# Splitting q and k on two engines, half a projection per unit, and another order in the front of a gated cross-attention kernel

**Profiler page.** How to read it: one execution, slowest core, us unless ns; L and a number is a source line. 1 busy time by engine, 2 the same in 40 slices (tenths; PEclk the granted TensorE clock), 3 DMA queues, 4 the chain that set the end, 5 groups by cost and what they waited for, 6 DMA issues and landing times.

```text
span 631.0 us, 10092 instructions
## 1 busy us (share of the span) xinstructions
PE 478.1 (76%) x3247; PEld 307.2 (49%) x3247; DVE 328.2 (52%) x936; ACT 200.9 (32%) x418; POOL 153.3 (24%) x173
## 2 busy tenths in 40 slices
PE   2728758867889679887888870097997989759998
PEld 1414434433654345544454550066775856346776
DVE  3263737356467655686556558025556565223333
ACT  1202024344333334344335400024443443113222
POOL 2153500260002700000000004743554345720000
PEclk9987759978999799999789985579999999869999
DMA  8157760043600218000600387355767856320001
GB/s 246 49 165 160 187 123 1 2 135 86 116 1 17 87 45 159 1 3 29 173 2 3 71 177 186 129 172 185 248 221 217 228 182 215 106 67 26 25 26 42
DMA packets 61300, 68.03 MB, mean 108 GB/s; under 512 B 6401, under 2 KB 56638, under 8 KB 61246
## 3 DMA queue, kind: packets, MB, share of 16 engines
q1 hardware_dynamic: 54423, 54.24, 32.6%
q0 software_dynamic: 4608, 12.59, 6.5%
q10 hardware_dynamic: 2218, 0.56, 0.4%
HBM read 40.20 MB, written 26.87 MB: 106 GB/s over the span
## 4 chain that ended last, share of the span: by engine, by line
PE 54%; DVE 15%; issue 11%; DMA 6%; SPq 5%; ACTq 4%; ACT 3%; DVEq 1%; another core or an unknown queue 1%
PE ps_pv L799 5%; DVE MX L1128 5%; PE ps_max L1000 5%; DMA QK<-MT 4%; PE ps_exp L781 4%; SPq L398 4%; PE ps_max L760 3%; PE ps_exp L943 3%; PE ps_max L958 3%; PE ps_a L971 3%; PE ps_d L1019 3%; PE ps_d L738 2%; PE ps_d L971 2%; PE ps_exp L988 2%; PE ps_d L695 2%
## 5 line engine op out<-in xcount | busy, mean ns | idle before, releaser
L1128 DVE TENSOR_REDUCE MX<-ps_max 128x1 f32<-128x384 f32 (+3 forms) x176 | 110.9, 640 | 99.5 <-PE ps_max L764 97.5
L614 ACT ACTIVATE PT<-ps_exp 128x512 f32<-128x512 f32 (+1 forms) x176 | 94.6, 560 | 163.1 <-PE ps_exp L786 152.7
L496 POOL DMA_INDIRECT xs_dram<-XS,POSI x48 | 47.1, 982 | 204.9 <-DVE POSI L1336 166.3
L781 PE MATMUL ps_exp<-QK 99*128 99x512 bf16 (+3 forms) x256 | 67.3, 316 | 22.4 <-DMA QK<-MT 22.4
L760 PE MATMUL ps_max<-QK 96*128 96x128 bf16 (+3 forms) x256 | 69.6, 324 | 8.8 <-DVE MX L1128 8.3
L467 POOL TENSOR_TENSOR Q<-Q,PARTS 128x512 f32<-128x512 f32 x16 | 18.5, 1157 | 154.2 <-ACT PARTS L549 152.6
L781 PEld LDWEIGHTS ps_exp<-QK 99*128 99x128 bf16 x256 | 22.9, 100 | 63.6 <-DMA QK<-MT 29.7
L799 PE MATMUL ps_pv<-PT,VA 128*32 128x128 f32 (+3 forms) x512 | 52.7, 478 | 0.0
L661 ACT ACTIVATE PT<-ps_max,B1T 64x128 f32<-64x128 f32 x93 | 34.0, 365 | 51.3 <-PE ps_max L958 27.7
L943 PE MATMUL ps_exp<-ident,Q 128*128 128x128 f32 x192 | 27.4, 287 | 28.6 <-DMA Q<-xs_dram 28.6
L764 PE MATMUL ps_max<-maskb,identb 128*128 128x128 bf16 x256 | 45.8, 231 | 0.0
(11 more groups left out here) (178 smaller groups left out, 806.7 us busy)
## 6 DMA issues: line engine op xcount, KB each, us to landing
QK<-parts_dram SPq DMA_DIRECT2D x48, 256.0 KB, 7.0
ys_dram<-PARTS SPq DMA_DIRECT2D x45, 256.0 KB
parts_dram<-PARTS SPq DMA_DIRECT2D x16, 384.0 KB, 2.5
Q<-xs_dram SPq DMA_DIRECT2D x24, 256.0 KB
X<-in_x_dram SPq DMA_DIRECT2D x4, 512.0 KB, 10.1
out_dram<-X SPq DMA_DIRECT2D x16, 128.0 KB, 1.7
XS<-in_ctx_dram SPq DMA_DIRECT2D x3, 512.0 KB, 4.4
QK<-in_L_ffn_q_w_dram SPq DMA_DIRECT2D x1, 1024.0 KB
```

What stands on the lines that cost most here:

```text
L496: nc.gpsimd.indirect_dma_start(out=xs_dram[s][:, :], out_offset=bass.IndirectOffsetOnAxis(ap=POSI[:, c:c + 1], axis=0), in_=XS[:, t, :], i ...
L614: nc.scalar.activation(PT[:, grp % 2, heads[0]:heads[-1] + 1, START[j]:START[j] + w], ps_exp[:, k % EXP_BANKS, 0:w * len(heads)].rearrange ...
L781: nc.tensor.matmul(ps_exp[:, k % EXP_BANKS, w * a:w * (a + 1)], k_of(b, HG * hg + h, ROWS_MAX, P * j, P * (j + 1)), q_of(b, HG * hg + h, R ...
L1128: nc.vector.tensor_reduce(MX[:, b % 2, hg, i, heads[0]:heads[-1] + 1], ps_max[:, k % MAX_BANKS, 0:w * len(heads)].rearrange("p (h s) -> p ...
```

**Timings so far.**

| | us |
|---|---|
| median of 3 runs | 633.11 |
| lowest, highest | 630.76, 635.38 |
| profiled execution, its own time | 632.93 |
| its span | 631.0 |
| PE busy, DVE busy, ACT busy, POOL busy | 478.1, 328.2, 200.9, 153.3 |
| first max unit, first exp unit | 67.07, 87.89 |
| first exp unit of batches 1, 2, 3 | 154.53, 235.98, 301.66 |
| last exp unit's scores | 355.35 |

**Computes.**

```python
x = x + tanh(g_xattn) * attn(ctx, layernorm(x))            # Wq, Wk, Wv, Wo; 16 heads, causal
q, k, v = fff(layernorm(x), tree) for each of three trees  # 4 levels, leaf MLP 256 -> 64 -> 256
x = x + tanh(g_ffn) * softmax(q @ k.T / 16) @ v
```

**Change tried.**

1. **Split shared.** POOL splits only halves 0 and 2. DVE's `evac_parts` for halves 1 and 3 writes the bf16 part first and then, in one `scalar_tensor_tensor`, the difference of the f32 value and that part; DVE's new `split` makes the other two parts with a copy and a subtraction, a unit later in the loop. The scale of q goes into `WQT` when that is evacuated. `parts_dve` counts DVE's halves, `parts_ready` POOL's.
2. **One piece per unit.** The transposes and projections of batch b + 2 and the output projection are issued one half in each of two units. x of batch b + 2 is transposed at 19 and 20 and no longer at 1; its `norm_in` on DVE moves from the batch's start to unit 16. ACT evacuates these one unit earlier than before. The banks of the two output halves change places.
3. **LEAD 18 to 20**, so `MINUS_AT` is two units earlier: 4, 15, 26, 37 and no longer 6, 17, 28, 39.
4. **Front.** The context of batch 0 is transposed first, ACT evacuates both its halves and both Wq and Wk; q and k of batch 0 come as soon as these are there. The bounce of batch 0 is cut by halves of the heads (24 DMAs of half the size), and the max units of the first 8 heads wait for the first half alone. q and k of batch 1 stand between max units 13 and 16, v of batch 1 after the last of the 20. `hold(12)` adds 12 matmuls without a use before the first max unit. DVE takes the statistics of batch 1 before it evacuates q of batch 0; those of batches 2 and 3 move into units 0 to 8 of batch 0. 16 small DMAs move from ACTq to POOL's queue, ahead of its first split.
5. **Later second norm of batch 0.** It starts at unit 27 of batch 1 and no longer at 16; its transposes and node scores are at units 0 and 2 of batch 2.

Constants and the order of the banks:

```diff
-LEAD = 18
+LEAD = 20
 LN_STEPS = 17
 ROUTE_STEPS = 9
-XT_AT, CT_AT, Q_AT, K_AT = 1, 18, 21, 24
+NORM_AT = 16
+CT_AT, XT_AT, Q_AT, K_AT = 17, 19, 22, 24
 V_AT, AOT_AT, O_AT = 7, 11, 13
-LN_AT, X2T_AT, NODE_AT = 16, 30, 34
+LN_AT, X2T_AT, NODE_AT = [None, 27, 16, 16], 30, 34
+X2T_LATE, NODE_LATE = 0, 2
 LN_PER_UNIT = 2
...
-        uses = [("a", ("w", 0)), ("d", ("w", 1)), ("a", ("w", 2)), ("d", ("w", 3)),
-                ("d", ("node", 0)), ("a", ("b1", 0))]
-        uses += front(0, ["xt", "ct", "q", "k", "v"]) + front(1, ["xt", "ct", "q", "k", "v"]) + [("a", ("m", 0))]
+        uses = front(0, ["ct"]) + [("a", ("w", 0)), ("d", ("w", 1))] + front(0, ["xt", "q", "k"]) + [("a", ("w", 2))]
+        uses += front(1, ["xt"]) + front(0, ["v"]) + [("d", ("w", 3)), ("d", ("node", 0)), ("a", ("b1", 0))]
+        uses += front(1, ["ct"]) + [("a", ("m", 0))] + front(1, ["q", "k", "v"])
...
+            if b == 2:
+                uses += scores(0)
...
             if ahead:
-                uses += front(ahead, ["ct", "q", "k"])
+                uses += front(ahead, ["ct", "xt", "q", "k"])
             uses += [("d", ("t", b, 1)), ("a", ("m", NG * b + 3))]
-            if b:
+            if b >= 2:
                 uses += scores(b - 1)
```

SP:

```diff
-            sp.dma_start(X[:, TB:2 * TB, :], xr[1]).then_inc(x_in[1], 16)
+                if n == 1:
+                    sp.dma_start(X[:, TB:2 * TB, :], xr[1]).then_inc(x_in[1], 16)
...
-                    sp.wait_ge(parts_ready, 4 * b + c + 1)
+                    sp.wait_ge(parts_dve if c % 2 else parts_ready, parts_done(b, c))
                     sp.dma_start(parts_dram[b, c // 2, :, P * (c % 2):P * (c % 2 + 1), :].rearrange("n p s -> p n s"),
-                                 PARTS[:, c, :, :]).then_inc(parts_out[c // 2], 16)
+                                 PARTS[:, c, :, :]).then_inc(parts_out[c // 2] if b else first_out[c % 2], 16)
...
+            def first_bounce_in():
+
+                for m in range(2):
+                    sp.wait_ge(first_out[m], 32)
+                    for s, used in enumerate((Q_PARTS, K_PARTS)):
+                        for g, n in enumerate(used):
+                            sp.dma_start(QK[g:ROWS:len(used), 0, s, H // 2 * S * m:H // 2 * S * (m + 1)].rearrange(
+                                "p (h s) -> p h s", h=H // 2),
+                                parts_dram[0, s, n, P * m:P * (m + 1), :].rearrange("(h p) s -> p h s", p=HD)
+                                ).then_inc(first_in[m], 16)
```

POOL:

```diff
+            def small(dst, src):
+                pool.dma_start(dst, src).then_inc(small_in, 16)
+
+            small(gates[:, 0:1], g_x.to_broadcast([P, 1]))
+            small(gates[:, 1:2], g_f.to_broadcast([P, 1]))
+            small(bvb[:, :], bv.rearrange("(a d) -> a d", a=1).to_broadcast([P, D]))
+            for s in range(SETS):
+                small(nbb[:, NODES * s:NODES * (s + 1)],
+                      trees[s][1].rearrange("(a d) -> a d", a=1).to_broadcast([P, NODES]))
+                pool.dma_start(RAWN[NODES * s:NODES * (s + 1), :], trees[s][0]).then_inc(node_in, 16)
+                for k in range(2):
+                    pool.dma_start(RAWB1[LEAVES * s:LEAVES * (s + 1), HID * k:HID * (k + 1)],
+                                   trees[s][3]).then_inc(node_in, 16)
+            small(bob[:, :], bo.rearrange("(a d) -> a d", a=1).to_broadcast([P, D]))
...
-                for c in range(4):
+                for c in (0, 2):
```

ACT (front and loop):

```diff
+            evac_ct(0)
+            evac_d(("ct", 0, 1), CT[:, 1, :], ps_d[:, :])
+            evac(("w", 0), WQT[:, :, :], wide[0], scale=HD ** -0.5)
+            evac_d(("w", 1), WKT[:, :, :], wide[1])
+            evac_xt(0)
+            evac_q(0)
+            evac_k(0)
+            evac(("w", 2), WVT[:, :, :], wide[0])
+            evac_xt(1)
+            evac(("b1", 0), B1T[:, :], ps_a[:, 0:SETS * LEAVES])
+            evac_ct(1)
             evac_minus_max(0)
             load_minus_max(0)
+            evac_q(1)
+            evac_k(1)
+            act.wait_ge(small_in, 16 * SMALLS)
+            nc.scalar.activation(tg[:, :], gates[:, :], ACT.Tanh).then_inc(tanh_done, 1)
...
-                            if NU * hg + u == XT_AT + 2:
+                            if NU * hg + u == CT_AT + 1:
+                                evac_ct(b + 2)
+                            if NU * hg + u == XT_AT + 1:
                                 evac_xt(b + 2)
-                            if NU * hg + u == CT_AT + 2:
-                                evac_ct(b + 2)
-                            if NU * hg + u == Q_AT + 2:
+                            if NU * hg + u == Q_AT + 1:
                                 evac_q(b + 2)
-                            if NU * hg + u == K_AT + 2:
+                            if NU * hg + u == K_AT + 1:
                                 evac_k(b + 2)
```

PE (max_unit, front and loop):

```diff
+                if b == 0 and n in (0, NU * NG // 2):
+                    pe.wait_ge(first_in[n // NU // 2], 16 * 12)
...
-            for b in range(2):
-                turn_x(b)
-                turn_ctx(b)
-                project_q(b)
-                project_k(b)
-                project_v(b)
+            turn_ctx(0)
+            turn_w(0)
+            turn_w(1)
+            turn_x(0)
+            project_q(0)
+            project_k(0)
+            turn_w(2)
+            turn_x(1)
+            project_v(0)
+            turn_w(3)
+            pe.wait_ge(node_in, 16 * 3 * SETS)
+            transposes(("node", 0), [RAWN[:, P * k:P * (k + 1)] for k in range(KT)])
+            transposes(("b1", 0), [RAWB1])
+            turn_ctx(1)
+            hold(12)
             for n in range(LEAD):
                 max_unit(0, n)
                 if n == NU + 2:
                     minus_max(0)
+                    project_q(1)
+                if n == NU + 4:
+                    project_k(1)
+            project_v(1)
...
+                    for half in range(2):
+                        if b and n == O_AT + half:
+                            project_o(b - 1, [half])
+                        if b + 2 < B:
+                            if n == CT_AT + half:
+                                turn_ctx(b + 2, [half])
+                            if n == XT_AT + half:
+                                turn_x(b + 2, [half])
+                            if n == Q_AT + half:
+                                project_q(b + 2, [half])
+                            if n == K_AT + half:
+                                project_k(b + 2, [half])
+                    if b == 2 and n == X2T_LATE:
+                        second_norm_pe(0)
+                    if b == 2 and n == NODE_LATE:
+                        node_scores_pe(0)
```

DVE (helpers, front and loop):

```diff
-                for dst in (Q32[:, c, :], PARTS[:, c, 0, :]):
-                    last = nc.vector.tensor_scalar(dst, ps_d[:, :], QSCALE[s], bias[:, s, 1:2], ALU.mult, ALU.add)
-                last.then_inc(d_free, 1)
+                link(nc.vector.tensor_scalar(PARTS[:, c, 0, :], ps_d[:, :], bias[:, s, 1:2], None, ALU.add))
+                nc.vector.scalar_tensor_tensor(out=Q32[:, c, :], in0=ps_d[:, :], scalar=bias[:, s, 1:2],
+                                               in1=PARTS[:, c, 0, :], op0=ALU.add, op1=ALU.subtract).then_inc(d_free, 1)
+
+            def split(what, c):
+                dve.wait_ge(d_free, turn[what] + 1)
+                link(nc.vector.tensor_copy(PARTS[:, c, 1, :], Q32[:, c, :]))
+                nc.vector.tensor_tensor(PARTS[:, c, 2, :], Q32[:, c, :], PARTS[:, c, 1, :],
+                                        ALU.subtract).then_inc(parts_dve, 1)
...
+                    ps, full, free = ((ps_a, a_full, a_free), (ps_d, d_full, d_free))[u]
...
+            evac_xt(0)
+            dve.wait_ge(x_in[1], 16)
+            for step in range(LN_STEPS):
+                row_stats(TB, 2 * TB, step)
+            evac_q(0)
+            split(("q", 0, 1), 1)
+            evac_k(0)
+            split(("k", 0, 1), 3)
+            norm_in(1)
+            evac_xt(1)
             dve.wait_ge(small_in, 16 * SMALLS)
-            evac(("w", 1), copy(WKT[:, :, :], wide))
+            evac_v(0)
             evac(("w", 3), copy(WOT[:, :, :], wide))
...
-            for b in range(1, B):
-                dve.wait_ge(x_in[b], 16)
-            for step in range(LN_STEPS):
...
-            evac_q(1)
-            evac_k(1)
-            evac_v(1)
             for k in range(LEAD):
                 maxima(k)
+                if k == NU + 3:
+                    evac_q(1)
+                if k == NU + 4:
+                    split(("q", 1, 1), 1)
+                if k == NU + 5:
+                    evac_k(1)
+                if k == NU + 6:
+                    split(("k", 1, 1), 3)
+            evac_v(1)
...
-                if b + 2 < B:
-                    norm_in(b + 2)
...
+                    for half in range(2):
+                        if b and k == O_AT + 1 + half:
+                            evac_back(b - 1, [half])
+                    if b == 0:
```

(56 more changed lines are left out.)

113 lines of the change are left out of this document (35 added, 78 removed).

**Outcome.** Faster: a run takes 6.6% less time than it did.

The changed kernel takes **589.5 us** (median, 588.5 to 594.4) against 631.9 of the kernel before in the same job: ratio 0.934, 95% interval 0.927 to 0.940. The forecast was 605 with a range of 592 to 621: the sign and the front were right, the gain of 42 us was forecast as 28, and the result lies 2.5 us under the range.

A forecast was written before the change was run, and what follows sets the result against it. PE, which every stage goes through in order, was taken as the bound: its work plus its queue's waits. From 632.9 us, 14.4 for the front and 14 for the loop gave 604.5, forecast as 605, range 592 to 621.

The forecast's parts named there:

- The front: Stretch before the first exp unit: that unit starts at 73.5 us against 87.89, a gain of 14.4 us.
- four milestones above: Front: q of batch 0 projected at 15.0 us, first max unit 45, maxima's DMAs 58, first exp unit 73.5.
- the rival of dear DMAs: Front: POOL's 16 small DMAs cost enough to lose its gain, at 2.2 us each; chance 0.06, 0.04 ending slower.
- The maxima's DMAs: Loop: PE's waits for the DMAs bringing a group's maxima, 14.8 us, lose 13 through LEAD 20.
- The projected halves: Loop: PE's waits for DVE's evacuation of a projected half, 8.7 us, lose 5.
- The output projection: Loop: PE's waits for DVE's evacuation of the output projection, 5.7 us, lose 1.
- DVE's added work: Loop: 11.7 us of added statistics and splits on DVE, of which 5 us show as a cost.
- The loop: Prediction's section on the four batches: sum of its terms -15.5 us, rounded to -14.
- a wait that goes is worth its length: PE's queue: a removed wait saves its own length if nothing else is late behind it.
- Wrong it would be if PE's clock falls in new places: Sign of being wrong: PE's clock, 0.62 in the front's last stretch and 0.91 to 0.97 in the loop, falls elsewhere.
- The first rival: Loop keeps its time as DVE is late instead: loop 0 to -4, front -14, 617 us; chance 0.18.
- The second: Rival: all 29.2 us of loop waits go, added work covered; loop -27, front -14, 592 us; chance 0.12.

The follow-up runs named there:

- the kernel with matmuls in the wait: Kernel before, LEAD 18, with 12 useless matmuls before the wait for the maxima's DMAs at the start of batches 1, 2 and 3: 627.7 us (0.993).
- the early maxima at LEAD 18: Kernel before, LEAD 18, with the maxima transposed and sent to their DMAs two units earlier, max units unmoved: 622.9 us (0.979).

**Why the prediction was right and wrong, step by step.**

- **The front** (-14.4): measured -12.6, and each of the four milestones above within 2 us. The path was right, PE's own work up to the first max unit. Two of its prices were low: the 12 matmuls took 4.06 and not 3, and the max units with batch 1's projections 29.2 and not 28.5. A third was far off and cost nothing: POOL's 16 DMAs were over by 14.2 and not 25.3, so the rival of dear DMAs never came near. The reads of batch 0, which I had made equal to PE, were not what PE waited for.
- **The maxima's DMAs** (-13): -12.0. **The projected halves** (-5): -5.8. **The output projection** (-1): -3.5. **Small waits** (0): -5.3. **DVE's added work** (+5): +7.1 at the max banks. **Two max units** (-1.5): -1.1. **PE's busy time** (0): -6.0. With the rounding (+1.5) that is the 12.6 us between the -14 of the forecast and the -26.6 measured.
- **Two of these agreements are luck.** The projected halves were to gain by the shared split; but that wait went with LEAD alone, POOL splitting all four halves, and with the last two steps of the split back on POOL it is 2.9 as in the changed kernel. And +7.1 at the max banks is a difference against a kernel with LEAD 18. Against the one with LEAD 20 alone it is +12.1 (1.1 to 13.2), and the other edits of the loop come out at +4.3 us together in the profiles (by the medians nearer to 0), where I had -5 - 1 + 5 = -1.
- **The failed step** is the price of the longer lead in *The loop*: 13 us of waits for the maxima's DMAs, and 1.5 for the two max units, 14.5 together. In the kernel before, LEAD 20 alone took 30.9 us off the loop in the profiles, 30.6 by the medians. By the waits of the two kernels 11.8 of it are the DMAs, 7.0 the projected halves, 5.0 the max banks, less 0.8 for the others; 7.9 are busy time of PE, of which the two units are 1.1. I had looked at one thing that LEAD moves, the place of the DMAs, and not at the max units and DVE's work on them, which moved too and gain 13.5 by themselves.
- **With it failed "a wait that goes is worth its length".** It took PE's work as fixed. Behind the waits at batch starts PE ran at the lower of its two clock levels, and keeping PE busy in three of them brought 7.0 us in the groups behind (the kernel with matmuls in the wait). How the 6.0 us of busy time divide over the waits that went is not shown.
- **"Wrong it would be if PE's clock falls in new places"** named the term with the sign turned round: it rose in old ones. The earlier trace rows showed 0.91 to 0.97 in the loop, a mean in which whole stretches at 0.50 were hidden; I hadn't looked at stretches of 5 us.
- **The first rival**, a loop that keeps its time, is refuted by the batches' lengths, though what it named, PE waiting at its banks for DVE, is there: 13.2 us. **The second**, all 29.2 us of waits gone and 592, came nearest, though not for its reason: 21.3 of the 29.2 went, and the added work was not covered.
- **POOL beside DVE**: the rule of the Trainium skill (SBUF — State Buffer, section Who interferes with whom) is that a VectorE instruction with two SBUF inputs and a GpSimd instruction that reads SBUF exclude each other. The trace agrees with it again, with 2.74 us for a subtraction of 0.69. It didn't decide: with the last two steps of all four halves on POOL the loop is 0.9 us longer.
- **The tail** was right to be left out of the argument and not in its length (276 forecast, 270.7 measured): profiles of the same code there differ by up to 9 us.

**What to carry to other kernels.**

Price a wait of TensorE twice, once as itself and once as the matmuls behind it at the lower clock, and look for the second in stretches of a few us, since a stage's mean hides it. But don't book the second price as won with the first: with the DMA waits gone and others in their place (the early maxima at LEAD 18) the clock was as low as before. A software pipeline's lead is worth a sweep by single units before anything is rebuilt: 18, 19, 20 and 21 gave 620, 601, 590 to 592 and 600 here, and with LEAD 20 alone the loop was no longer than with all that was rebuilt around it. When one constant moves two things, undo them one at a time: here neither alone gave half of what both did.

**What the runs showed of the hardware that I had not expected.**

A plain DMA issued on POOL's queue occupied POOL for 0.49 to 0.65 us (the first 0.76), little more than half of an indirect one (0.96), beside a VectorE that was busy nearly all the time. Reads issued on SPq took the queue as long at half the size as at the whole: 24 of 128 KB 16.01 us, 0.67 each, 12 of 256 KB 7.85, 0.65 each. A granted clock of 0.50 for 5 us followed a stretch in which PE was busy 2.00 of 5 us; with 12 matmuls without a use in that wait it stayed at 1.00.
